# Sparse search attention: three maxima ahead of a branch, a small sum on another engine, value products one slot later

## The chip, the cores and the metric

The kernel runs on one core of one Trainium2 chip. A core has TensorE (PE, matrix products into PSUM), VectorE (DVE), ScalarE (ACT), GpSimd (POOL) and SyncE (SP, which issues the DMAs). Each engine takes its own instructions in order and waits at semaphores for the others. The metric is the device time of one execution, in microseconds; the time given is the median of three runs.

## The reference, cut to what matters

The program is two transformer-like layers. Only the second layer's sparse attention is touched. For 8 batches, 16 heads, 512 queries and 512 keys it computes

```python
scores = jnp.einsum('bhqd,bhkd->bhqk', Q, K) / np.sqrt(d)
k_keep = int(s * (1.0 - SPARSITY))            # 51 of 512
vals, idx = jax.lax.top_k(scores, k_keep)
sparse = jnp.zeros((n, s)).at[rows, idx].set(vals)
attn = jax.nn.softmax(sparse, axis=-1)
out = jnp.einsum('bhqk,bhkd->bhqd', attn, V)
```

So for each row of 512 scores the kernel needs the 51st largest score (the threshold), the largest score (for the softmax), and then the products with V of the kept and of the dropped columns.

## The kernel before, in words

`search_attention` works on **groups** of 16 tiles (4 heads x 4 blocks of 128 queries; a tile is 128 queries x 512 keys). There are 32 groups. One pass of the loop body, here called a **step**, has 16 **slots** (`for s in range(SLOTS)`), and in each step the engines work on different groups at once: scores and first counts of a new group, the search of the one before, the final selection of the one before that, and the output of the third and fourth back. The order within a slot is written out by hand in each engine's `emit`; the engines meet through semaphores alone.

- **TensorE** (L1229 to L1317): per slot, the fresh score tiles of the slot (L1253, into the two banks of `cb`, 16 tiles over slots 1 to 12 by the table `FINALS`), a product for the mask of kept columns (L1272, into `g_p`), and two for the exponentials (L1281, L1282, into `h_p`). Four times a step `values` (L1230) does eight products with V (L1238, L1241). In slot 0 it turns the flags of rows that the search could not settle into one row (L1259, L1260), after a wait for `fail`. L1292 and L1299 rebuild the score rows of one tile per row for a second try (`score_v`).
- **VectorE** (L1469 on): per slot, the eight largest of a tile of already thresholded scores (`eight`, L1397, in `middle`), the copy of the fresh scores (`copy`, L1383) and the mask (`masks`, L1467). In front of that: flags (L1494, L1495), `largest` (L1501), eight of `score_v` (L1508), then a register load of the flags and a branch (L1509, L1510). `middle` is laid out twice: with tests of each tile's flag for the rare step in which one is raised, and, in the `Else`, without. Behind slot 12: the threshold is picked (L1517 to L1529), written with the largest score into `stat` (L1533, L1535), split in three bf16 parts (L1542 to L1548), and then mask 13, `finish` and masks 14 and 15.
- **ScalarE** (L1323 on): per slot, three counts of scores above a level (`tally`, L1333, L1337) and one exponential (L1353). In slot 14 it counts `score_v` (L1358).
- **GpSimd** (L1066 on): products of the count's signs with the scores (`under`, L1088), which `eight` reads, the updates of the levels (`update`), `choose` (L1121) once a step, `join` (L1157), and `close` (L1165), whose last result `fail` the flag product of TensorE waits for.

## Time and profile before

| what | us |
|---|---|
| median of three runs | 3785.1 (3782.34 to 3807.63) |
| the profiled execution | 3788.73 |
| its span in the trace | 3786.9 |
| first to last flag test of the search, in the span | 1152.6 to 2881.5 |
| a step of the search without a raised flag | about 54.7 |

The trace of one execution can be read by engine and line. A row of the timeline has the start from the span's begin, the duration, the engine, the line, what it writes and reads and, in brackets, how long the engine sat idle before it and what ended that. PEclk is the granted TensorE clock as a share of 2.4 GHz. 28 of the 31 steps between the first and the last flag test have no raised flag; three have one or two tiles that go through the slow path of L1412 to L1424.

### The profile page before, as it was taken

To read this page: it belongs to the slowest core of one execution; us is meant where nothing else is said; L and a number is where in the kernel's file an instruction comes from. 1 tells how busy PE (TensorE), PEld (TensorE's weight loads), DVE (VectorE), ACT (ScalarE), POOL (GpSimd) and SP (SyncE) were. 2 spreads that over 40 slices of the span, in tenths; PEclk is the share of its full clock that TensorE was granted. 3 is DMA by queue.
4 is the path that set the end of the run, shared out by engine and by line. 5 is a ranking of instruction groups with operands and counts; after the bars stand their busy time and mean duration, and the time that the engine had idled before them with its cause. 6 is when DMAs were issued, how large, how long until landed. Compare 5 with 4: busy or idle time off the path is not lost. (4 is left out here: it accounts for less than half of the span.)

```text
span 3786.9 us, 66963 instructions
## 1 busy us (share of the span) xinstructions
PE 2863.0 (76%) x16367; PEld 1178.5 (31%) x16367; DVE 2358.1 (62%) x5178; ACT 2118.6 (56%) x4614; POOL 1160.6 (31%) x2620
## 2 busy tenths in 40 slices
PE   6888877997734775777777778777777747888878
PEld 4665655775510111111111111111111421222234
DVE  3454553334536777777787777778776425777745
ACT  2444432332358775778777787777773223666620
POOL 0000000001017664666656666665663010000000
PEclk8888888998655665655555655665566655999987
DMA  2000000000731100000100100100100062111100
GB/s 55 2 2 2 2 2 23 1 0 4 227 116 30 31 26 22 26 24 27 31 21 26 31 20 26 31 26 21 31 22 16 1 195 68 50 49 42 45 9 23
DMA packets 132826, 133.44 MB, mean 35 GB/s; under 512 B 16872, under 2 KB 115464, under 8 KB 132432
## 3 DMA queue, kind: packets, MB, share of 16 engines
q1 hardware_dynamic: 132432, 129.49, 11.9%
q14 instruction: 306, 2.51, 0.2%
q8 instruction: 88, 1.44, 0.2%
HBM read 73.73 MB, written 54.53 MB: 34 GB/s over the span
## 5 line engine op out<-in xcount | busy, mean ns | idle before, releaser
L1333 ACT ACTIVATE se_junk<-se_score,se_nt 128x512 bf16<-128x512 f32 x1024 | 725.9, 713 | 111.9 <-DVE se_score L1383 54.3
L1088 POOL TENSOR_TENSOR se_work<-se_side,se_score 128x512 f32<-128x512 bf16 x512 | 588.5, 1164 | 228.7 <-DVE se_ext L1397 189.6
L1353 ACT ACTIVATE se_w<-se_h_p 128x512 f32<-128x512 f32 x512 | 300.9, 588 | 396.0 <-PE se_h_p L1282 395.6
L1272 PE MATMUL se_g_p<-se_stack_q,se_stack_k 54*128 54x512 bf16 x512 | 289.0, 564 | 304.0 <-DVE se_drop L1467 299.3
L1467 DVE TENSOR_SCALAR se_drop<-se_g_p 128x512 bf16<-128x512 f32 x512 | 352.3, 688 | 162.3 <-PE se_g_p L1272 156.5
L1383 DVE TENSOR_SCALAR_CACHE_REDUCE se_score<-se_cb 128x512 f32<-128x512 f32 x512 | 346.9, 679 | 161.6 <-PE se_cb L1253 154.2
L1397 DVE MAX8 se_ext<-se_work 128x8 f32<-128x512 f32 x512 | 351.2, 687 | 96.7 <-issue 96.7
L1787 DVE TENSOR_REDUCE dn_stat<-dn_s_p 128x1 f32<-128x512 f32 x512 | 324.4, 684 | 132.9 <-PE dn_s_p L1729 129.6
L1337 ACT ACTIVATE se_side<-se_score,se_level 128x512 bf16<-128x512 f32 x512 | 362.4, 713 | 3.5 <-POOL se_level L1110 2.5
L1281 PE MATMUL se_h_p<-se_drop,se_neg_i 128*128 128x512 bf16 x512 | 291.3, 569 | 63.7 <-ACT se_w L1353 62.9
L1767 ACT ACTIVATE dn_e<-dn_h_p 128x1024 f32<-128x1024 f32 x256 | 252.5, 1023 | 149.8 <-PE dn_h_p L1720 146.4
L1253 PE MATMUL se_cb<-se_score_k,se_score_q 48*128 48x512 bf16 x512 | 275.6, 585 | 70.2 <-DVE se_score L1383 37.3
L1282 PE MATMUL se_h_p<-se_stack_q,se_stack_k 54*128 54x512 bf16 x512 | 288.7, 564 | 0.0
L1729 PE MATMUL dn_s_p<-dn_stack_k,dn_stack_q 48*128 48x512 bf16 x512 | 194.6, 417 | 94.0 <-DVE dn_stat L1787 57.3
L1238 PE MATMUL se_u_p<-se_w,se_vq 128*32 128x512 f32 x1024 | 246.5, 1056 | 0.7 <-ACT se_w L1353 0.7
L1272 PEld LDWEIGHTS se_g_p<-se_stack_q,se_stack_k 54*128 54x128 bf16 x512 | 53.0, 104 | 526.8 <-DVE se_drop L1467 445.1
L1955 POOL COPY li_hs<-h2T 128x512 f32<-128x512 f32 (+1 forms) x8 | 4.9, 622 | 643.4 <-POOLq L2207 544.8
L1333 ACT ACTIVATION_READ_ACCUMULATOR se_junk<-se_score,se_nt 128x1 f32 x1024 | 196.7, 192 | 0.0
L1708 PE MATMUL dn_u_p<-dn_e,dn_vq 128*32 128x512 f32 x1024 | 147.7, 651 | 6.7 <-ACT dn_e L1767 6.7
L1281 PEld LDWEIGHTS se_h_p<-se_drop,se_neg_i 128*128 128x128 bf16 x512 | 52.7, 103 | 317.3 <-ACT se_w L1353 175.5
L2049 ACT ACTIVATE ge_act<-ge_up_p 128x1024 f32<-128x1024 f32 x64 | 65.5, 1024 | 147.5 <-PE ge_up_p L2005 147.4
L2147 DVE SCALAR_TENSOR_TENSOR ge_acc<-ge_out_p,ge_share,ge_acc 128x128 f32<-128x128 f32 x224 | 64.7, 344 | 117.0 <-PE ge_out_p L2018 117.0
(346 smaller groups left out, 4949.3 us busy)
## 6 DMA issues: line engine op xcount, KB each, us to landing
parts<-ps_part SPq DMA_DIRECT2D x144, 128.0 KB, 2.3
se_stack_k<-parts SPq DMA_DIRECT2D x128, 96.0 KB, 2.6
parts<-pd_part SPq DMA_DIRECT2D x96, 128.0 KB, 2.4
v_store<-ps_v SPq DMA_DIRECT2D x8, 1024.0 KB, 4.5
se_vq<-v_store SPq DMA_DIRECT2D x32, 256.0 KB, 2.7
v_store<-pd_v SPq DMA_DIRECT2D x8, 1024.0 KB, 4.9
dn_vq<-v_store SPq DMA_DIRECT2D x32, 256.0 KB, 2.6
se_score_q<-parts SPq DMA_DIRECT2D x64, 96.0 KB, 2.3
```

The source lines that it names most:

```text
L1088: pool.tensor_tensor(work[:, j % 8, :], side[:, j, :], score[:, (r - back) % 2, j, :], ALU.mult).then_inc(s_wk, 1)
L1253: pe.matmul(cb[:, tile % 2, :], score_q[rows_of(i), r % 2, i // 2, t * P:(t + 1) * P], score_k[rows_of(i), r % 2, i // 2, :], start=True, ...
L1272: pe.matmul(g_p[:, :], stack_k[rows_of(i, STAT), q, SIDE_MASK, i // 2, at], stack_q[rows_of(i, STAT), q, i // 2, :], start=True, stop=True ...
L1281: pe.matmul(h_p[:, :], neg_i[:, :], drop[:, ch % 2, i, :], start=True, stop=False)
L1282: pe.matmul(h_p[:, :], stack_k[rows_of(i, STAT), q, SIDE_EXP, i // 2, at], stack_q[rows_of(i, STAT), q, i // 2, :], start=False, stop=True ...
L1333: act.activation(junk[:, n % 2, :], score[:, p, col, :], ACT.Sign, bias=nt[:, p, col:col + 1], accum_out=cs[:, p, rnd, col:col + 1]).then_ ...
L1337: act.activation(side[:, col, :], score[:, p, col, :], ACT.Sign, bias=level[:, p, col:col + 1], scale=-1.0, accum_out=cs[:, p, rnd, col:co ...
L1353: act.activation(w[:, ch % 2, i, :], h_p[:, :], ACT.Exp).then_inc(s_exp, 1)
L1383: dve.tensor_scalar(score[:, p, j, :], cb[:, j % 2, :], 1.0, LOW, ALU.mult, ALU.max, accum_out=rmax[:, p, j:j + 1]).then_inc(s_cf[j % 2], 1)
L1397: dve.max(ext[:, q, j, 1:9], work[:, j % 8, :]).then_inc(s_fin, 1)
L1467: dve.tensor_scalar(drop[:, ch % 2, i, :], g_p[:, :], 0.0, None, ALU.is_lt).then_inc(s_mk, 1)
L1787: dve.tensor_reduce(stat[:, r % 2, t, i:i + 1], s_p[:, n % 2, :], AX.X, ALU.max, negate=True).then_inc(s_max[n % 2], 1)
```

## The change

Three edits. `largest` and the second half of `stat` go from VectorE to GpSimd's `choose`, and the factor -0.5 of the threshold is folded into `solved` and `plain`, so that one VectorE operation writes the first half of `stat`. Three of the sixteen `eight` are issued in front of the register load and the branch. Each `values` of TensorE is issued one slot later, behind that slot's fresh scores.

```diff
-        thr_all = sb("thr_all", [P, TILES])
+        AHEAD = 3
-        OLD, NEW = 42, 11
+        OLD, NEW = 45, 11
...
                     def choose():
                         wait(pool, s_cnt, COUNTS * g)
+                        for k in range(2):
+                            wait(pool, s_cf[k], TILES // 2 * g)
...
                         did(pool.tensor_scalar(low[:, par, :], nt[:, par, :], 0.0, None, ALU.is_ge))
+                        at = (r - 1) % QUADS * TILES
+                        did(pool.tensor_tensor(largest[:, :], rmax[:, par, :], m.mean[:, batch(1), at:at + TILES], ALU.add))
+                        wait(pool, s_fl, g - 2)
+                        wait_own()
+                        did(pool.tensor_scalar(stat[:, par, :, :, 1].rearrange("p t i -> p i t"),
+                                               largest[:, :].rearrange("p (i t) -> p i t", t=TB), 0.0, -1.0, ALU.max, ALU.mult))
                         did(pool.tensor_scalar(ext[:, par, 0:TILES, 0], nt[:, par, :], -1.0, None, ALU.mult))
...
-                        did(pool.tensor_tensor(solved[:, par, :], sel[:, :], ok_v[:, 0:1].to_broadcast([P, TILES]), ALU.mult))
-                        wait_own()
-                        did(pool.tensor_scalar(plain[:, par, :], solved[:, par, :], -1.0, 1.0, ALU.mult, ALU.add))
-                        wait_own()
-                        did(pool.tensor_tensor(fail[:, par, :], wide[:, :], plain[:, par, :], ALU.mult), s_cfin)
+                        did(pool.tensor_tensor(picked[:, :], sel[:, :], ok_v[:, 0:1].to_broadcast([P, TILES]), ALU.mult))
+                        wait_own()
+                        did(pool.tensor_scalar(solved[:, par, :], picked[:, :], -0.5, None, ALU.mult))
+                        did(pool.tensor_scalar(plain[:, par, :], picked[:, :], 0.5, -0.5, ALU.mult, ALU.add))
+                        wait_own()
+                        did(pool.tensor_tensor(fail[:, par, :], wide[:, :], picked[:, :], ALU.subtract), s_cfin)
...
+                        if s == LAG + 3 and ends(g):
+                            values(TB - 1, 4)
+                        lag_back, lag_k = late(s - 1)
+                        if s and keys(g, lag_back) and lag_k % QUAD == 2 and lag_k >= QUAD:
+                            values(lag_k // QUAD - 1, lag_back)
                         if finals(g) and s == 0:
...
-                        if s == LAG + 2 and ends(g):
-                            values(TB - 1, 4)
...
-                            if i == 2 and ch >= 1:
-                                values(ch - 1, back)
...
-                            eight(tile)
+                            if tile >= AHEAD:
+                                eight(g, q, tile)
...
-                        wait_own()
                         for k in range(2):
                             wait(dve, s_cf[k], TILES // 2 * (g - 1))
-                        at = (r - 2) % QUADS * TILES
-                        did(dve.tensor_tensor(largest[:, :], rmax[:, q, :], m.mean[:, batch(2), at:at + TILES], ALU.add))
-                        wait_own()
...
                         dve.max(ext[:, q, TILES, 1:9], score_v[:, :]).then_inc(s_fin, 1)
+                        for j in range(AHEAD):
+                            eight(g, q, j)
                         any_flag = dve.value_load(flags[0:1, 0:1], min_val=0, max_val=2 * P)
...
-                        did(dve.scalar_tensor_tensor(thr_all[:, :], solved[:, q, :], thr[:, TILES:], thr_plain[:, :], ALU.mult, ALU.add))
-                        wait_own()
...
-                        dve.tensor_scalar(stat[:, q, :, :, 0].rearrange("p t i -> p i t"), thr_all[:, :].rearrange("p (i t) -> p i t", t=TB),
-                                          -0.5, None, ALU.mult).then_inc(s_sel, 1)
-                        dve.tensor_scalar(stat[:, q, :, :, 1].rearrange("p t i -> p i t"), largest[:, :].rearrange("p (i t) -> p i t", t=TB),
-                                          0.0, -1.0, ALU.max, ALU.mult).then_inc(s_sel, 1)
+                        did(dve.scalar_tensor_tensor(stat[:, q, :, :, 0].rearrange("p t i -> p i t"), by_head(solved[:, q, :]), thr[:, TILES:],
+                                                     by_head(thr_plain[:, :]), ALU.mult, ALU.add))
```

**TensorE, slots 3 and 4 of a step.** `se_cb` are fresh scores, `se_u_p` the products with V, `se_g_p` the mask's product, `se_h_p` the exponential's. Before:

```order
L1253 MATMUL se_cb<-se_score_k,se_score_q 128x512 x2
L1238 MATMUL se_u_p<-se_w,se_vq 32x512 x4
L1241 MATMUL se_u_p<-se_drop,se_vpq 32x512 x4
L278 REGISTER_ALU
L1272 MATMUL se_g_p<-se_stack_q,se_stack_k 128x512
L1281 MATMUL se_h_p<-se_drop,se_neg_i 128x512
L1282 MATMUL se_h_p<-se_stack_q,se_stack_k 128x512
L278 REGISTER_ALU
L1253 MATMUL se_cb<-se_score_k,se_score_q 128x512
L278 REGISTER_ALU
L1272 MATMUL se_g_p<-se_stack_q,se_stack_k 128x512
```

With the change (its lines have other numbers):

```order
L1262 MATMUL se_cb<-se_score_k,se_score_q 128x512 x2
L278 REGISTER_ALU
L1284 MATMUL se_g_p<-se_stack_q,se_stack_k 128x512
L1293 MATMUL se_h_p<-se_drop,se_neg_i 128x512
L1294 MATMUL se_h_p<-se_stack_q,se_stack_k 128x512
L278 REGISTER_ALU
L1262 MATMUL se_cb<-se_score_k,se_score_q 128x512
L1247 MATMUL se_u_p<-se_w,se_vq 32x512 x4
L1250 MATMUL se_u_p<-se_drop,se_vpq 32x512 x4
L278 REGISTER_ALU
L1284 MATMUL se_g_p<-se_stack_q,se_stack_k 128x512
```

The products with V now stand behind slot 3's mask and exponential products and behind slot 4's score. In slots 1 and 9 they only change places with that slot's fresh scores (one tile in slot 1, two in slot 9); in slot 13, which has no scores, they change places with the rebuilding of `score_v` (L1299).

**VectorE, front of a step.** `se_flags` are the flags, `se_ext` the eights. Before:

```order
L1495 TENSOR_REDUCE se_flags<-se_db 1x1
L278 ISA
L278 REGISTER_ALU x2
L1501 ISA
L1501 TENSOR_TENSOR se_largest<-se_rmax,mean 128x16
L278 REGISTER_ALU
L1508 MAX se_ext<-se_score_v 128x8
L1509 TENSOR_LOAD se_flags
L1509 ISA x2
L1510 COMPARE_AND_BRANCH
L278 ISA
L1397 MAX se_ext<-se_work 128x8
```

With the change:

```order
L1506 TENSOR_REDUCE se_flags<-se_db 1x1
L278 ISA
L278 REGISTER_ALU
L1515 MAX se_ext<-se_score_v 128x8
L278 ISA
L1400 MAX se_ext<-se_work 128x8
L278 REGISTER_ALU
L1400 MAX se_ext<-se_work 128x8
L278 REGISTER_ALU
L1400 MAX se_ext<-se_work 128x8
L1518 TENSOR_LOAD se_flags
L1518 ISA x2
```

The sum is gone and three maxima stand between the one of `score_v` and the register load (the branch, L1519, is the next row); behind the branch the first tile now begins with its copy.

## Rows read from the trace of the kernel before

**Rows 1.** The windows view: one step, then the whole search; columns in the first line.

```profile
core 0: us, PE busy (x) PEld busy (x) DVE busy (x) ACT busy (x) POOL busy (x), PEclk, DMA share, GB/s
1820.20:1875.00 54.80, 42.45 (x139) 9.53 (x138) 42.03 (x93) 43.35 (x116) 34.79 (x81) 0.56 0.09 26
1152.60:2881.50 1728.90, 1263.35 (x4124) 287.40 (x4123) 1313.80 (x2870) 1315.48 (x3494) 1076.57 (x2468) 0.58 0.09 25
```

**Rows 2.** The page, costliest groups: busy us, mean ns, idle before, what ended it.

```profile
L1353 ACT ACTIVATE se_w<-se_h_p 128x512 f32<-128x512 f32 x512 | 300.9, 588 | 396.0 <-PE se_h_p L1282 395.6
L1272 PE MATMUL se_g_p<-se_stack_q,se_stack_k 54*128 54x512 bf16 x512 | 289.0, 564 | 304.0 <-DVE se_drop L1467 299.3
```

**Rows 3.** The timeline of DVE, front of a step: start, us, instruction, [idle before].

```profile
1820.30 0.15 DVE L1495 TENSOR_REDUCE se_flags<-se_db 1x1 int32<-1x16 f32 x1
1820.85 1.17 DVE L1501 TENSOR_TENSOR se_largest<-se_rmax,mean 128x16 f32<-128x16 f32 x1 [0.40 <-DVE se_flags L1495]
1822.31 0.69 DVE L1508 MAX8 se_ext<-se_score_v 128x8 f32<-128x512 f32 x1 [0.29 <-DVE se_largest L1501]
1826.05 0.69 DVE L1397 MAX8 se_ext<-se_work 128x8 f32<-128x512 f32 x1 [3.05 <-issue]
1826.66 0.67 DVE L1383 TENSOR_SCALAR_CACHE_REDUCE se_score<-se_cb 128x512 f32<-128x512 f32 x1
...
1827.26 0.69 DVE L1467 TENSOR_SCALAR se_drop<-se_g_p 128x512 bf16<-128x512 f32 x1
```

**Rows 4.** One source line in 1936:1937, a step with a flag: DVE’s sequencer.

```profile
L1431 DVEq TENSOR_LOAD <-se_flags x1: 313/313/313, 1936.4 to 1936.4; - x1
```

**Rows 5.** The timeline of DVE in that step.

```profile
1935.85 0.69 DVE L1383 TENSOR_SCALAR_CACHE_REDUCE se_score<-se_cb 128x512 f32<-128x512 f32 x1 [0.89 <-DVEq L1435]
...
1937.07 0.68 DVE L1397 MAX8 se_ext<-se_work 128x8 f32<-128x512 f32 x1
```

**Rows 6.** The timeline of PE in the step of rows 3.

```profile
1828.00 0.61 PE L1272 MATMUL se_g_p<-se_stack_q,se_stack_k 54*128 54x512 bf16 x1 [3.01 <-DVE se_drop L1467]
...
1830.47 1.93 PE L1238 MATMUL se_u_p<-se_w,se_vq 128*32 128x512 f32 x8
...
1832.77 0.60 PE L1272 MATMUL se_g_p<-se_stack_q,se_stack_k 54*128 54x512 bf16 x1
...
1834.67 0.63 PE L1272 MATMUL se_g_p<-se_stack_q,se_stack_k 54*128 54x512 bf16 x1
```

**Rows 7.** The timeline of ACT in that step.

```profile
1834.49 0.60 ACT L1353 ACTIVATE se_w<-se_h_p 128x512 f32<-128x512 f32 x1 [1.97 <-PE se_h_p L1282]
...
1837.10 0.57 ACT L1353 ACTIVATE se_w<-se_h_p 128x512 f32<-128x512 f32 x1
```

**Rows 8.** The timeline of DVE in that step, around slot 9.

```profile
1849.37 0.69 DVE L1383 TENSOR_SCALAR_CACHE_REDUCE se_score<-se_cb 128x512 f32<-128x512 f32 x1 [2.81 <-PE se_cb L1253]
...
1851.19 0.69 DVE L1467 TENSOR_SCALAR se_drop<-se_g_p 128x512 bf16<-128x512 f32 x1
```

**Rows 9.** The timeline of DVE, tail of the step before.

```profile
1808.62 1.09 DVE L1529 SCALAR_TENSOR_TENSOR se_thr_all<-se_solved,se_thr,se_thr_plain 128x16 f32<-128x16 f32 x1
1809.74 1.09 DVE L1533 TENSOR_SCALAR se_stat<-se_thr_all 128x16 f32<-128x16 f32 x1
...
1811.83 0.69 DVE L1467 TENSOR_SCALAR se_drop<-se_g_p 128x512 bf16<-128x512 f32 x1
```

**Rows 10.** The timeline of POOL beside that tail.

```profile
1807.39 3.41 POOL L1088 TENSOR_TENSOR se_work<-se_side,se_score 128x512 f32<-128x512 bf16 x3
```

**Rows 11.** One source line over the span: the cast that follows in the tail.

```profile
L1542 DVE CAST se_stat_part<-se_stat x32: 195/197/1030, 1188.5 to 2912.8; 128x32 bf16<-128x32 f32 x32
```

**Rows 12.** The timeline of POOL: end of one step, middle of the next.

```profile
1818.01 0.21 POOL L1179 TENSOR_SCALAR se_plain<-se_solved 128x16 f32<-128x16 f32 x1 [0.20 <-POOL se_solved L1177]
...
1857.92 1.15 POOL L1161 TENSOR_TENSOR se_q_sel<-se_q_sel 112x512 bf16<-112x512 bf16 x1 [1.34 <-DVE se_q_sel L1451]
```

**Rows 13.** Groups by line, POOL: a small strided operation.

```profile
L1155 POOL TENSOR_SCALAR se_ext<-se_nt 128x16 f32<-128x16 f32 x32 | 9.1, 284 | 0.0
```

More of the change, by code:

```diff
@@ L1384, in copy, with eight @@
                                       accum_out=rmax[:, p, j:j + 1]).then_inc(s_cf[j % 2], 1)
+                def eight(g, q, j):
+                    wait(dve, s_wk, TILES * (g - 2) + j + 1)
+                    carry()
+                    dve.max(ext[:, q, j, 1:9], work[:, j % 8, :]).then_inc(s_fin, 1)
                 def middle(g, r, batch, general):
@@ L1391, in middle @@
                     base = (TILES + 1) * (g - 2)
-                    def eight(j):
-                        wait(dve, s_wk, TILES * (g - 2) + j + 1)
-                        carry()
-                        dve.max(ext[:, q, j, 1:9], work[:, j % 8, :]).then_inc(s_fin, 1)
                     def take_out(j):
@@ L1490, in wait_own @@
                         def wait_own():
-                            wait(dve, s_sel, 11 * (g - 2) + n[0])
+                            wait(dve, s_sel, 8 * (g - 2) + n[0])
                         o = used(dve, g, "flag")
@@ L1528, in emit @@
                         wait_own()
-                        did(dve.scalar_tensor_tensor(thr_all[:, :], solved[:, q, :], thr[:, TILES:], thr_plain[:, :], ALU.mult, ALU.add))
-                        wait_own()
                         st, sr = stat[:, q, :, :, :], stat_rest[:, :, :, :]
+                        by_head = lambda x: x.rearrange("p (i t) -> p i t", t=TB)
                         wait(dve, s_fl, g - 3)
-                        dve.tensor_scalar(stat[:, q, :, :, 0].rearrange("p t i -> p i t"), thr_all[:, :].rearrange("p (i t) -> p i t", t=TB),
-                                          -0.5, None, ALU.mult).then_inc(s_sel, 1)
-                        dve.tensor_scalar(stat[:, q, :, :, 1].rearrange("p t i -> p i t"), largest[:, :].rearrange("p (i t) -> p i t", t=TB),
-                                          0.0, -1.0, ALU.max, ALU.mult).then_inc(s_sel, 1)
-                        n[0] += 2
+                        did(dve.scalar_tensor_tensor(stat[:, q, :, :, 0].rearrange("p t i -> p i t"), by_head(solved[:, q, :]), thr[:, TILES:],
+                                                     by_head(thr_plain[:, :]), ALU.mult, ALU.add))
                         wait_own()
```

## The prediction

> **What bounds the kernel now.** I read the windows first, then the page's costliest groups for idle time, then one step engine by engine in the timeline. The search runs from 1152.6 to 2881.5 us of the span, 31 steps between the first flag test and the last, and a step without a raised flag takes 54.8 us in which no engine is busy for more than 43.4: ScalarE 43.35, TensorE 42.45, VectorE 42.03, GpSimd 34.79 [rows 1]. So no engine's sum is the bound; a ring of waits is. ScalarE's exponential stands idle for TensorE's `h_p`, 396 us in the whole run, and TensorE's mask product for VectorE's mask, 304 us [rows 2]. The ring, as I follow it: flags, largest, eight of `score_v`, branch, first copy and mask on VectorE; mask and exponential products on TensorE; exponentials on ScalarE; around again for each slot; then VectorE's threshold tail, mask 13, its exponential, ScalarE's count of `score_v`, GpSimd's `close`, and the next flags. All engines meet at that last point, so whatever is taken out of the ring between two flag tests shortens the step, and the rest only moves idle time. TensorE's clock is granted at 0.56 to 0.58 [rows 1], so mostly at its lower level, 1.2 GHz.
>
> **Front of the branch.** Before, the reduction of the flags starts at 1820.30, `largest` at 1820.85, the eight of `score_v` at 1822.31, and the first instruction behind the branch at 1826.05: 3.74 us behind that eight, 3.05 of them idle with nothing released [rows 3]. In the step with a raised flag the sequencer starts the register load of the second tile at 1936.4, while the copy that began at 1935.85 still runs and before the eight that precedes the load has begun (1937.07) [rows 4, 5]. So VectorE's sequencer works ahead of its engine, and what stands in front of the far branch runs while the branch is on its way.
> With `largest` gone, the eight of `score_v` can start between 1820.85 (where `largest` did) and 1821.14 (0.29 later, what it waited behind `largest`'s end); I take 1821.14, because the same waits on other semaphores still stand there. Each hoisted eight costs the sequencer 0.28 us (two instructions, mask and eight, in the 0.55 from 1935.85 to 1936.4 [rows 4, 5]), so the target of the branch begins at 1821.14 + 0.83 + 3.74 = 1825.71, and what begins there is now the first copy, which began at 1826.66: 0.95 earlier. Bounds: 1.24 with 1820.85; and if the load waits until the third eight starts, three pitches of 0.61 (from eight to copy, rows 3) take the place of 0.83: 1826.71, or 0.05 later than before. By the Trainium skill (TensorE: Matmul & The Clock Gate, the table at its head) VectorE's queue is a strict FIFO of 8; by that four maxima fit and the 0.95 stands, though the rows show only two instructions waiting. The hoisted eights themselves find their products ready, since GpSimd makes the first three in the step before.
> The mask behind that copy releases TensorE's product of slot 2 at 1828.00, after 3.01 us of idle [rows 3, 6]. It comes 0.95 earlier, and the mask product of slot 4 (1834.67 [rows 6]), with the same matmuls between, at 1833.72.
>
> **Values one slot on.** Before, eight value products stand ahead of slot 3's mask product: they begin at 1830.47, it at 1832.77 [rows 6], so 2.30 us, and slot 3's exponential starts 1.72 behind it at 1834.49, after 1.97 of idle; slot 4's exponential cannot come before 1837.10, three counts later [rows 7]. After, slot 3's goes ahead of the values, and slot 4's is released by its own product: 1833.72 + 1.72 = 1835.44, 1.66 earlier. From there to slot 8 ScalarE has no idle time before an exponential, so 1.66 is carried on. In slot 9 the copy waits 2.81 for fresh scores behind the values, and the mask follows at 1851.19 [rows 8]; with the scores in front the copy's wait goes, but the values now stand before slot 9's mask product, so the mask waits instead and the exponential of slot 9 still has the values before it. I count no second gain there. Front and values together: 1.7 us up to VectorE's rebuilding of the query rows in slot 11. Bounds: 0.95 (the values give nothing), 2.8 (the whole wait of slot 9's copy goes).
> In slot 1 and 13 the moved values stand beside idle time: in slot 1 TensorE afterwards waits for the mask anyhow (the 3.01 above), and in slot 13 mask 13 stands behind VectorE's tail. If that cover were gone, either would cost up to 2.30.
>
> **The tail.** The sum of durations says that `thr_all` (1.09 and 0.03) and the second `stat` (0.2) are saved, 1.3 us. I do not believe it. These operations of 16 columns last 1.09 each because GpSimd is in three products of 3.41 us from 1807.39 to 1810.80 [rows 9, 10]: the tensor_scalar of 1809.74 ends at 1810.83, right behind the third. In another step the cast that follows has lasted 1.030 instead of 0.197 [rows 11]. So the next operation in line is held in place of the removed one, the block ends when it did, and two operations of about 0.2 less follow it: 0.3 us with their rounding. The Trainium skill (SBUF — State Buffer, Who interferes with whom) says that a VectorE instruction with two SBUF inputs, or a copy, cast or tensor_scalar in a 2-port mode, is fully blocked by GpSimd's instruction; by that rule the removed operation is no saving while the products run, and the rows agree; without it the tail would give 1.3.
>
> **GpSimd.** `choose` gets a sum and a strided tensor_scalar, the second like the one of 284 ns [rows 13], with a wait of 0.20 between them as in `close` [rows 12]: about 0.7 in all. `join` behind it has 1.34 us of idle before VectorE's rebuilt rows [rows 12]; these now come 1.7 earlier, and `choose` starts earlier too, by 0.9 to 1.6 with ScalarE and the eights, so between 0 and 0.2 shows; I take 0.2. In `close` the results take three links as before, but one operation more is issued between: 0.16 on the way to `fail`. Bounds: 0.16 and 0.9. The DMAs move with TensorE and have no shorter notice: the value loads wait for the last values of slot 4 and have till slot 9, and behind them on SyncE's queue stand only the loads of the next scores, which wait for the rebuilt scores of slot 12 anyhow.
>
> **Sum.** 1.7 + 0.3 - 0.36 = 1.64 us a step; 31 steps, those with raised flags counted alike, since two thirds of it (`largest`, values) is there too: 51 us. The profiled execution took 3788.7, 3.6 above the median of 3785.1; 3788.7 - 51 = 3737.7, against the median **3734**.
>
> **Rivals.**
> - *The tail runs clear of GpSimd's products.* `join` and VectorE both move, and if the three products shift by half a block VectorE slips through: 1.3 instead of 0.3, `choose` hidden. 3.0 a step, 93 us, 3692. For it: the cast's median of 0.197 [rows 11] shows that the operations behind the third product run free. Against: products and tail both follow from the same rebuilt rows, so they move together. Chance 0.2.
> - *The change does not do what it says: the wait is kept.* VectorE's load waits for the hoisted maxima, so the front gives -0.05, or the values give nothing because they only stand before another product that is waited for. 0.65 a step, 20 us, 3765. For it: mask 9 does wait. Against: rows 4. Chance 0.2.
> - *Slower: the fresh scores hold up the values.* TensorE is in order. Slot 4's score may start only when the copy of slot 3's first tile has freed its bank, slot 9's second only when slot 8's copy has; before, the values filled that time. It decides where VectorE is later than TensorE's last exponential product of the slot, which I see about 1.0 us from true in slot 4. If VectorE lags by one slot of its own (eight, copy, mask at 0.61, so 1.8) in both places, 3.6 are lost against 1.64 won: 2.0 a step, 61 us, 3846. Chance 0.07.
> - My forecast keeps 0.53.
>
> **Range and chances.** A range of 3690 to 3770 takes in the forecast with its bounds (0.8 to 2.5 a step), both milder rivals, and leaves out the slower one and the tails. One per cent, 38 us, is about what a measurement can tell here, as the three runs spread over 25. It takes 1.2 us a step: 0.47 of the forecast and the first rival lie beyond it, 0.67; within it the second and the rest of the forecast, 0.26; slower by more, 0.07.
>
> **What would show it.** VectorE's idle before the branch's first instruction down from 3.05 to about 2, with the three eights at 0.6 pitch in front; first copy about 5.4 behind the flags' reduction (6.36 before); slot 9's copy without its 2.81 and the mask there waiting for `g_p`; the cast of the tail at 1.0 instead of 0.2; idle before `join` near 0; a step of 53. If the cast stays at 0.2 and the step is under 52, the first rival was right; a register load that starts with the third eight is the second; scores of slot 4 or 9 that wait for VectorE's copies with TensorE idle, the third.

## The result, and the profile after

The changed kernel takes 3677.28 us (median of four runs, 3675.26 to 3680.19) against 3784.68 for the kernel before: ratio 0.9704, 95% interval 0.9672 to 0.9736, so 107 us less, where 51 were forecast and 95 was the edge of the range. The sign was right, and so were the mechanisms at the front and in the tail; the place where the moved values pay was not, and the front was sized too small.

The profiled execution took 3680.19, its span is 3678.4. The windows view, one step without a raised flag and then the search (columns as in [rows 1]):

```profile
2199.96:2251.48 51.52, 42.40 (x136) 10.27 (x138) 40.85 (x90) 43.53 (x116) 35.49 (x84) 0.53 0.09 28
1145.74:2774.96 1629.22, 1215.06 (x4049) 290.90 (x4123) 1283.84 (x2777) 1318.80 (x3494) 1098.20 (x2561) 0.59 0.10 27
```

The search went from 1728.90 [rows 1] to 1629.22: 99.7 of the 108.5 us by which the span is shorter. ScalarE is as busy as before (1318.8 against 1315.5) and GpSimd a little busier; TensorE has 48 us less and VectorE 30 less (`largest` took 1.17 a step [rows 3]). What went is mostly waiting. The page's costliest groups, idle time last:

```profile
L1363 ACT ACTIVATE se_w<-se_h_p 128x512 f32<-128x512 f32 x512 | 300.9, 588 | 308.3 <-PE se_h_p L1294 308.1
L1284 PE MATMUL se_g_p<-se_stack_q,se_stack_k 54*128 54x512 bf16 x512 | 286.1, 559 | 186.7 <-DVE se_drop L1478 181.4
```

Against [rows 2], ScalarE waits 88 us less for `h_p` and TensorE 117 less for VectorE's mask. VectorE's timeline at the front of that step:

```profile
2200.04 0.15 DVE L1506 TENSOR_REDUCE se_flags<-se_db 1x1 int32<-1x16 f32 x1
2200.68 0.70 DVE L1515 MAX8 se_ext<-se_score_v 128x8 f32<-128x512 f32 x1 [0.49 <-DVE se_flags L1506]
2201.29 1.86 DVE L1400 MAX8 se_ext<-se_work 128x8 f32<-128x512 f32 x3
2204.98 0.69 DVE L1393 TENSOR_SCALAR_CACHE_REDUCE se_score<-se_cb 128x512 f32<-128x512 f32 x1 [1.83 <-PE se_cb L1262]
```

The first copy comes 4.94 behind the reduction of the flags, 6.36 in [rows 3]; the idle time before it is 1.83 instead of 3.05. (The profile puts this wait down to fresh scores; but the scores that this copy reads are made within 1 us of the flags, and in e2 below the same wait, 1.96 in the median, is put down to nothing. So it is the branch.) TensorE and then VectorE around slot 9:

```profile
2223.05 1.06 PE L1262 MATMUL se_cb<-se_score_k,se_score_q 48*128 48x512 bf16 x2
2224.04 1.93 PE L1247 MATMUL se_u_p<-se_w,se_vq 128*32 128x512 f32 x8
2225.74 0.65 PE L1250 MATMUL se_u_p<-se_drop,se_vpq 128*32 128x512 bf16 x4
2226.33 0.60 PE L1284 MATMUL se_g_p<-se_stack_q,se_stack_k 54*128 54x512 bf16 x1
```

```profile
2223.85 0.69 DVE L1393 TENSOR_SCALAR_CACHE_REDUCE se_score<-se_cb 128x512 f32<-128x512 f32 x1 [0.30 <-PE se_cb L1262]
2224.47 0.69 DVE L1400 MAX8 se_ext<-se_work 128x8 f32<-128x512 f32 x1
2225.07 0.67 DVE L1393 TENSOR_SCALAR_CACHE_REDUCE se_score<-se_cb 128x512 f32<-128x512 f32 x1
2227.06 0.69 DVE L1478 TENSOR_SCALAR se_drop<-se_g_p 128x512 bf16<-128x512 f32 x1 [1.30 <-PE se_g_p L1284]
```

The copy's wait of 2.81 [rows 8] is 0.30, and copy, eight, copy now run beside the values; the mask waits 1.30 for them, but starts with its product. Before, those three operations stood behind the values, and the mask 1.82 behind the copy [rows 8]. GpSimd before `join`, and its three products; then VectorE's tail beside them:

```profile
2231.80 2.29 POOL L1088 TENSOR_TENSOR se_work<-se_side,se_score 128x512 f32<-128x512 bf16 x2
2234.37 1.16 POOL L1169 TENSOR_TENSOR se_q_sel<-se_q_sel 112x512 bf16<-112x512 bf16 x1 [0.29 <-DVE se_q_sel L1462]
...
2238.63 3.41 POOL L1088 TENSOR_TENSOR se_work<-se_side,se_score 128x512 f32<-128x512 bf16 x3
```

```profile
2238.99 0.84 DVE L1536 TENSOR_TENSOR se_thr_plain<-se_thr,se_plain 128x16 f32<-128x16 f32 x1
2239.87 1.09 DVE L1541 SCALAR_TENSOR_TENSOR se_stat<-se_solved,se_thr,se_thr_plain 128x16 f32<-128x16 f32 x1
2240.99 1.10 DVE L1547 CAST se_stat_part<-se_stat 128x32 bf16<-128x32 f32 x1
2242.13 0.19 DVE L1549 TENSOR_TENSOR se_stat_rest<-se_stat,se_stat_part 128x32 f32<-128x32 f32 x1
2242.35 0.20 DVE L1551 CAST se_stat_part<-se_stat_rest 128x32 bf16<-128x32 f32 x1
2242.58 0.26 DVE L1553 TENSOR_TENSOR se_stat_part<-se_stat_rest,se_stat_part 128x32 bf16<-128x32 f32 x1
2242.85 0.69 DVE L1478 TENSOR_SCALAR se_drop<-se_g_p 128x512 bf16<-128x512 f32 x1
```

Three VectorE operations end just behind the three ends of GpSimd's products (2239.79, 2240.91, 2242.04), and the cast is one of them: 1.10 instead of 0.197 [rows 11]. That is the tail as forecast, and 11 of the 23 steps counted below have it. In the other 12 VectorE is ahead of the three products; the first operations run free and later ones are held. One such step, where the products begin at 1816.18:

```profile
1815.68 0.17 DVE L1536 TENSOR_TENSOR se_thr_plain<-se_thr,se_plain 128x16 f32<-128x16 f32 x1
...
1816.19 1.21 DVE L1547 CAST se_stat_part<-se_stat 128x32 bf16<-128x32 f32 x1
1817.43 1.08 DVE L1549 TENSOR_TENSOR se_stat_rest<-se_stat,se_stat_part 128x32 f32<-128x32 f32 x1
1818.55 1.09 DVE L1551 CAST se_stat_part<-se_stat_rest 128x32 bf16<-128x32 f32 x1
...
1819.88 0.69 DVE L1478 TENSOR_SCALAR se_drop<-se_g_p 128x512 bf16<-128x512 f32 x1
```

Mask 13 starts 1.04 behind the last product before, 0.74 in the 11 steps, 0.28 in eight of the 12, and in four at its end or ahead of it.

Below, times within a step are medians over the 23 steps from the fourth to the 29th without a raised flag, counted from the flags' cast. Before and after: first copy 6.44 and 5.14; exponential of slot 4 16.77 and 14.33; of slot 9 30.97 and 28.46; slot 9's copy 29.28 and 24.53, its mask 31.10 and 27.74; rebuilt query rows 36.38 and 32.20; `join` 37.85 and 34.83; mask 13 46.56 and 42.89; next flags 54.81 and 51.50.

One of these medians misleads. After the change the query rows come at 31.9 to 32.2 in 12 steps, the ones with VectorE ahead of the products, and at 32.9 to 34.1 in the other 11; the median of 32.20 is the last of the first group, the mean is 32.72 (36.50 before). The two groups are two levels of TensorE's granted clock: over 28 to 32 us from the flags it is 0.90 to 1.00 in the 12 and 0.50 in the 11, and the mean step is 51.02 and 51.96.

### The profile page after: what moved, and what is told of

It is laid out like the page before. It is cut to its first block and busy times, and to the rows that moved or that the text cites. A ratio compares the mean times of both kernels' runs of the same rounds, so it can differ in the third digit from the quotient of the medians.

```text
span 3678.4 us, 66798 instructions
## 1 busy us (share of the span) xinstructions
PE 2804.4 (76%) x16288; PEld 1176.2 (32%) x16367; DVE 2326.9 (63%) x5082; ACT 2122.1 (58%) x4614; POOL 1183.0 (32%) x2716
## 5 line engine op out<-in xcount | busy, mean ns | idle before, releaser
L1262 PE MATMUL se_cb<-se_score_k,se_score_q 48*128 48x512 bf16 x512 | 266.3, 564 | 67.2 <-DVE se_score L1393 34.5
L1293 PE MATMUL se_h_p<-se_drop,se_neg_i 128*128 128x512 bf16 x433 | 243.9, 563 | 44.9 <-ACT se_w L1363 42.9
L1293 PEld LDWEIGHTS se_h_p<-se_drop,se_neg_i 128*128 128x128 bf16 x512 | 52.6, 103 | 292.7 <-ACT se_w L1363 185.4
```

Of the source, the lines that this page charges most:

```text
L1262: pe.matmul(cb[:, tile % 2, :], score_q[rows_of(i), r % 2, i // 2, t * P:(t + 1) * P], score_k[rows_of(i), r % 2, i // 2, :], start=True, ...
L1293: pe.matmul(h_p[:, :], neg_i[:, :], drop[:, ch % 2, i, :], start=True, stop=False)
```

## The experiments

The search time is the window from first to last flag test in the profiled execution. The rest of the program, which no kernel touches, spanned 2048 to 2083 us there, so the search tells more than the total; it is one execution's, and the changed kernel and the five that came out like it lie between 1625.7 and 1629.3. Each ratio is to runs of the kernel before made beside that kernel's.

| kernel | median us | ratio to before, 95% | search | step |
|---|---|---|---|---|
| before | 3784.7 | | 1728.9 | 54.81 |
| hoisting alone (e2) | 3783.5 | 1.0004 (0.9979 to 1.003) | 1726.7 | 54.99 |
| `largest` alone (e5) | 3744.9 | 0.9905 (0.9867 to 0.9942) | 1684.9 | 53.51 |
| hoisting and `largest` (e13) | 3738.9 | 0.9875 (0.9827 to 0.9923) | 1673.5 | 53.13 |
| values alone (e1) | 3735.8 | 0.9855 (0.9815 to 0.9894) | 1680.8 | 53.21 |
| slot 9's values alone (e9) | 3754.5 | 0.9918 (0.9889 to 0.9947) | 1707.0 | 54.57 |
| slot 4's alone (e15) | 3779.7 | 0.9977 (0.9951 to 1.0002) | 1715.1 | 54.40 |
| slot 13's alone (e16) | 3787.2 | 1.0003 (0.9972 to 1.0035) | 1726.1 | 54.70 |
| changed | 3677.3 | 0.9704 (0.9672 to 0.9736) | 1629.2 | 51.50 |
| without hoisting (e6) | 3688.3 | 0.9736 (0.9702 to 0.9771) | 1644.8 | 52.51 |
| slot 9's values back (e3) | 3716.6 | 0.9819 (0.9791 to 0.9846) | 1654.0 | 52.38 |
| slot 4's back (e4) | 3692.2 | 0.9744 (0.9707 to 0.978) | 1626.5 | 51.30 |
| slot 13's back (e14) | 3682.6 | 0.975 (0.969 to 0.9809) | 1626.2 | 51.24 |
| slots 1, 4, 13 back (e17) | 3706.2 | 0.9779 (0.9754 to 0.9804) | 1641.2 | 51.86 |
| `largest` in `close` (e7) | 3672.6 | 0.9695 (0.9659 to 0.9731) | 1629.3 | 51.50 |
| the same, slot 13's back (e18) | 3685.8 | 0.9735 (0.9709 to 0.9762) | 1626.2 | 51.27 |
| tail operation back (e8) | 3689.2 | 0.9738 (0.9703 to 0.9773) | 1625.7 | 51.13 |
| `join` first (e10) | 3742.3 | 0.9886 (0.9835 to 0.9936) | 1679.9 | 53.22 |
| `join` first, `largest` in `close` (e11) | 3744.0 | 0.9883 (0.9829 to 0.9937) | 1689.1 | 53.78 |
| six hoisted (e12) | 3705.5 | 0.9755 (0.9704 to 0.9805) | 1643.9 | 51.78 |

**The values (e1, e9, e15, e16 on the kernel before; e3, e4, e14, e17 on the changed one).** e1 moves all of them:

```diff
-                        if s == LAG + 2 and ends(g):
-                            values(TB - 1, 4)
...
-                            if i == 2 and ch >= 1:
-                                values(ch - 1, back)
...
+                        if s == LAG + 3 and ends(g):
+                            values(TB - 1, 4)
+                        lag_back, lag_k = late(s - 1)
+                        if s and keys(g, lag_back) and lag_k % QUAD == 2 and lag_k >= QUAD:
+                            values(lag_k // QUAD - 1, lag_back)
```

e15 moves only the lines with `LAG`; e9 only slot 9's, with the old lines kept for the rest (e16 in the same way with 10 and chunk 1; e17 is e9's edit on top of e13):

```diff
-                            if i == 2 and ch >= 1:
+                            if i == 2 and ch >= 2:
...
+                        lag_back, lag_k = late(s - 1)
+                        if s and keys(g, lag_back) and lag_k == 6:
+                            values(0, lag_back)
```

e3 takes slot 9's back (e14 slot 13's in the same way; e4 the lines with `LAG`):

```diff
-                        if s and keys(g, lag_back) and lag_k % QUAD == 2 and lag_k >= QUAD:
+                        if s and keys(g, lag_back) and lag_k % QUAD == 2 and lag_k > 6:
...
+                            if i == 2 and ch == 1:
+                                values(0, back)
```

> The kernel before with the four groups of value products one slot on and nothing else. Theory W (the gain sits in slot 9: VectorE's copy, eight, copy, which stood behind the values there, now run beside them): slot 9's copy loses its 2.8 us of wait, the mask of slot 9 and all after it come 2 us or more earlier, and the whole is 50 to 75 us faster than before (about 2 us a step). Rival F (the front of the branch opens the step, and the values only move a wait, as the prediction had it): 0 to 25 us faster.

> The changed kernel with only the values of slot 9 put back where they stood, at the end of slot 8, ahead of slot 9's fresh scores. Theory W: slot 9's copy waits 2 us or more for its scores again, the mask of slot 9 comes 1.5 to 2.3 us later, and the run takes 40 to 70 us more than the changed kernel (3715 to 3750). Rival F: under 15 us more (3675 to 3692).

> The changed kernel with only the last values of a group put back to slot 3, behind slot 3's scores and ahead of its mask product. Theory W: the mask of slot 3 and the exponential of slot 3 come 2.3 us later again, the mask product of slot 4 hardly moves, and since ScalarE has three counts between exponentials the delay of slot 4's exponential is 0.5 to 2 us; 10 to 35 us more than the changed kernel. Rival F (the value products' place is worth nothing): within 10 us of it.

> The kernel before with only one of the four values of a step moved: slot 9's, from the end of slot 8 to behind slot 9's fresh scores. All four moved took 1.59 off the step of 54.81 (search 1729 to 1681). Theory W (the gain of the move is VectorE's copy, eight, copy running beside slot 9's values): the step falls to 53.2 to 53.6, search about 1685 to 1690, total about 3741. Rival S (slot 4's and slot 13's places carry it, as the prediction had it for slot 4): the step stays at 54.3 or more, total 3770 or more.

> The changed kernel with only slot 13's values back ahead of the rebuilding of score_v. Theory V (that move gains, by 0.7: before, the rebuilding stood behind the values and began 0.76 after GpSimd's join had ended; in the changed kernel it begins 0.06 after): rebuilding and threshold tail 0.4 to 0.9 later, step 51.9 to 52.4, total 3690 to 3705. The prediction's account (the move costs and gives nothing, cover on both sides): step 51.5, total 3677.

> The kernel before with only the last values moved, from slot 3 to slot 4. The prediction's account: slot 4's exponential 0.7 earlier (16.77 to 16.1) and that carried to the end of ScalarE's row in slot 8; Theory H agrees here, since in the kernel before VectorE's eights still stand in the row. The difference is at the end: if slots 9 to 13 hand it on, step 54.1, total about 3765; if their old places eat it (VectorE's copies wait for the scores behind the values), step 54.6 or more, total 3780.

> The kernel before with only slot 13's values moved behind the rebuilding of score_v. Theory V: the rebuilding starts with join's end, 0.7 earlier, and VectorE's threshold tail with it as far as GpSimd's products let it: step 54.1 to 54.6, total 3760 to 3778. The prediction's account: step 54.8, total 3785.

> The changed kernel with the values of slots 1, 4 and 13 back at their old places: front, largest, and slot 9's values alone. So far, in search time from first to last flag test: before 1729, front and largest 1674, the changed kernel 1629; slot 9 back alone cost 25, slot 4 or 13 back alone nothing. If slot 9's place carries what the values give behind the new front, the search is 1629 to 1640, step 51.3 to 51.8, total 3677 to 3690. If slots 4 and 13 stand in for each other (either alone suffices), it is 1645 to 1655, step 52.0 to 52.4, total 3695 to 3715.

e1: the four moves together give 48.1 of search; slot 9's copy comes 3.17 earlier and its mask 1.78. Theory W's total holds at its low end, its 2 us at the mask not quite. e3: Theory W's total holds at its low end too, but the mask of slot 9 is 0.86 later, not 1.5 to 2.3.

Slot 9: taken back from the changed kernel it costs 24.8 us of search, added to front and `largest` (e13 to e17) it gives 32.3, alone 21.9. In e3 slot 9's copy comes at 26.78 instead of 24.53, the mask at 28.60 instead of 27.74, the query rows at 33.90 instead of 32.20 (in the mean 33.83 and 32.72), while its exponential stays (28.49 and 28.46): the gain runs through VectorE, not ScalarE. In e9 VectorE's wait goes too:

```profile
2279.79 0.69 DVE L1386 TENSOR_SCALAR_CACHE_REDUCE se_score<-se_cb 128x512 f32<-128x512 f32 x1 [0.70 <-PE se_cb L1253]
...
2283.00 0.69 DVE L1470 TENSOR_SCALAR se_drop<-se_g_p 128x512 bf16<-128x512 f32 x1 [1.30 <-PE se_g_p L1275]
```

Yet of 2.32 at the copy and 0.94 at the mask only 0.43 reach the query rows and 0.23 the step in the median. The mean step is 0.67 shorter, as eight of the 23 steps are 1.3 to 2.3 shorter and the other fifteen at most 0.6; why these eight is not traced. The step is Rival S's, the total neither theory's: alone, slot 9 pays 21.9 of the 32.3 that it adds behind the new front. Slot 4's place does what the prediction said when it is alone (exponential of slot 4 16.06, 0.71 earlier), but of that 0.41 reach the step, between the two expectations, and the interval of the total takes in no change at all. In the changed kernel it is worth nothing: with it back (e4), that exponential still comes at 14.29, and the total's 15 more lie outside the search. Slot 13's is worth nothing either way: the rebuilding of `score_v` starts 0.59 later in e14, but mask 13 at 42.92 as before, since GpSimd's products hold the tail; Theory V falls. e17 lies between its two expectations, 12.0 of search from the changed kernel. It differs from e4 in slots 1 and 13 alone, and by 14.7; since slot 13 back costs nothing, most of this points at slot 1, by itself or with 13.

**Front and `largest` (e2, e5, e6, e12, e13).** e2 is the kernel before with the hoisting alone:

```diff
                         for _ in range(FINALS[s]):
-                            eight(tile)
+                            if tile >= AHEAD:
+                                eight(g, q, tile)
...
                         dve.max(ext[:, q, TILES, 1:9], score_v[:, :]).then_inc(s_fin, 1)
+                        for j in range(AHEAD):
+                            eight(g, q, j)
```

e13 is the changed kernel with e1's edit undone, e5 with that and no hoisting. e6, and e12 with a 6, change one number:

```diff
-        AHEAD = 3
+        AHEAD = 0
```

> The kernel before with three eights ahead of the branch and nothing else; largest stays on VectorE. Both theories expect the eights to run while the branch is fetched: the idle time before the branch's first instruction falls from 3.05 to 1.2 to 2.1 us, and the copy behind it starts 0 to 0.1 us (if each hoisted eight costs the sequencer 0.2 us) or 0.25 us earlier to later. Theory W: since the first copy hardly moves, the run is within 15 us of before. Rival F: 25 us or more faster.

> The kernel before with one of the three edits: largest and stat move to GpSimd and the factor is folded, no maximum is hoisted, the values stay at their old places. The search of before is 1729 us from first to last flag test, of the changed kernel 1629; the values alone took 48 off that sum, the hoisting alone 2. Theory M (the missing half is the sum itself: VectorE's eight of score_v, and with it the branch, starts 1.37 us earlier as in the changed kernel, and the first copy and mask behind the branch keep all of it): first copy about 5.1 behind the flags' cast (6.44 before), step about 53.4, search about 1685, total about 3742. Theory I (the parts only pay together: the slot 9 values keep VectorE waiting, so an earlier front is eaten by a longer wait of slot 9's copy): first copy 5.1 all the same, but slot 9's mask less than 0.5 earlier, step 54.4, search 1715, total about 3772.

> The changed kernel with no maximum in front of the branch. If the hoisting is worth what the prediction's clause on the sequencer makes of it (each hoisted eight costs 0.28 instead of 0.61), the first copy moves from 5.14 to about 5.5 behind the flags' cast, the step from 51.5 to 51.9, total about +11 on 3677. If the register load waits for the hoisted eights (as the hoisting alone suggested: its first copy came at 6.53 against 6.44), the first copy stays at 5.1; the eights of slots 1 to 3 come back between copy and mask, which delays the mask of slot 2 by up to 0.6: step 51.5 to 52.1, total 3677 to 3695.

> The changed kernel with six eights ahead of the branch instead of three. Without any the step was 52.51, with three 51.50. If the register load and the branch are fetched while the eights run (the sequencer ahead of its engine), the idle time in front of the first copy, now about 2.1, shrinks to 0.3 and the copy stays at 5.1 behind the flags' cast; eights of slots 4 to 6 go from the row, step 51.2 to 51.5, since ScalarE sets the pace there; total about 3670. If the load must wait until a queue of VectorE has room, the branch comes later by up to three pitches of 0.61, copy at 6.0 to 7.0, step 52.0 to 53.0, total about 3700 to 3720.

> The changed kernel with all four values back at their old places: front and largest alone. Theory H (the two hoisted eights that the prediction did not count, those of slots 2 and 3, take 1.2 us out of VectorE's row ahead of slot 4, so front and largest give the exponential of slot 4 its whole 2.4 without any move of values): exponential of slot 4 at 14.3 behind the flags' cast, copy of slot 9 at about 27, step 52.4 to 52.9 (the values then give 0.9 to 1.4 in slots 9 and 13), total about 3715. The prediction's account (front 0.95, the rest from the values in slot 4): exponential of slot 4 at 15.8, step 53.5, total about 3745.

VectorE's timeline of e6 and of e12, from the eight of `score_v` to the first instruction behind the branch:

```profile
2214.94 0.69 DVE L1515 MAX8 se_ext<-se_score_v 128x8 f32<-128x512 f32 x1 [0.48 <-DVE se_flags L1506]
2218.58 0.69 DVE L1400 MAX8 se_ext<-se_work 128x8 f32<-128x512 f32 x1 [2.95 <-issue]
```

```profile
2222.61 0.69 DVE L1515 MAX8 se_ext<-se_score_v 128x8 f32<-128x512 f32 x1 [0.49 <-DVE se_flags L1506]
2223.23 3.64 DVE L1400 MAX8 se_ext<-se_work 128x8 f32<-128x512 f32 x6
2227.84 0.69 DVE L1393 TENSOR_SCALAR_CACHE_REDUCE se_score<-se_cb 128x512 f32<-128x512 f32 x1 [0.97 <-issue]
```

In the medians the branch's first instruction comes 3.67 behind that eight with none hoisted, 4.42 with three, 5.04 with six: 0.25 and 0.21 for each, not 0.61 (VectorE's pitch). The sequencer's own rows say the same, first of the changed kernel's step above, then of e12's:

```profile
L1518 DVEq TENSOR_LOAD <-se_flags x1: 308/308/308, 2201.4 to 2201.4; - x1
```

```profile
L1518 DVEq TENSOR_LOAD <-se_flags x1: 305/305/305, 2223.9 to 2223.9; - x1
```

The load starts 0.1 behind the start of the first of three maxima, and 0.7 behind that of the first of six, with four yet to start. It does so in all 23 steps (0.07 to 0.09 and 0.71 to 1.07), so it does not wait for them. By the Trainium skill (TensorE: Matmul & The Clock Gate, the table at its head) VectorE's queue takes 8; the trace agrees as far as four waiting ones go. In e12 neither expectation came, though its total lies in the second's range: the copy is 0.62 later, the search 15 longer. In e6 the total fits both expectations and the step neither; the first copy (4.99) is nearer to the second, but its reason, a load that waits, is not so. `largest` alone gives 44.0 (Theory M: 1.45 at the first copy, 1.41 in slot 8, 1.29 a step), hoisting alone 2.2, on top of `largest` 11.4, on top of `largest` and values 15.6. It does not bring the first copy forward (4.99 without in e5 and e6, 5.08 in e13, 5.14 in the changed kernel); what it takes out are the eights of slots 2 and 3 from the row behind, and in the means the exponential of slot 4 comes 0.41 earlier from e5 to e13 and 0.57 from e6 to the changed kernel. Why that gives nothing without `largest` (e2, where the mask of slot 2 is 0.31 later) is not traced. In e13 the exponential of slot 4 came at 15.32, between Theory H (14.3) and the prediction's account (15.8): both fall.

**GpSimd and the tail (e7, e8, e10, e11, e18).**

e7 moves the two new operations from `choose` to the head of `close` (e18 does that too, with slot 13's values back):

```diff
                     def close():
+                        at = (r - 1) % QUADS * TILES
+                        did(pool.tensor_tensor(largest[:, :], rmax[:, par, :], m.mean[:, batch(1), at:at + TILES], ALU.add))
+                        wait(pool, s_fl, g - 2)
+                        wait_own()
+                        did(pool.tensor_scalar(stat[:, par, :, :, 1].rearrange("p t i -> p i t"),
+                                               largest[:, :].rearrange("p (i t) -> p i t", t=TB), 0.0, -1.0, ALU.max, ALU.mult))
```

e8 puts one VectorE operation back into the tail:

```diff
-                        did(dve.scalar_tensor_tensor(stat[:, q, :, :, 0].rearrange("p t i -> p i t"), by_head(solved[:, q, :]), thr[:, TILES:],
-                                                     by_head(thr_plain[:, :]), ALU.mult, ALU.add))
+                        did(dve.scalar_tensor_tensor(thr_all[:, :], solved[:, q, :], thr[:, TILES:], thr_plain[:, :], ALU.mult, ALU.add))
+                        wait_own()
+                        did(dve.tensor_scalar(stat[:, q, :, :, 0].rearrange("p t i -> p i t"), by_head(thr_all[:, :]), 1.0, None, ALU.mult))
```

e10 changes GpSimd's order; e11 does both, this and e7's:

```diff
-                    unders((1, 2), 1)
                     if counts(g):
                         join()
+                    unders((1, 2), 1)
```

> The changed kernel with GpSimd's two new operations (largest, second half of stat) moved from choose to the front of close, ahead of its wait for the counts of score_v, where GpSimd is idle. Theory J (GpSimd's join is late by choose since q_sel comes 4.2 earlier and join only 3.0): join 0.7 to 1.1 us earlier, the three products and VectorE's tail with it, step 50.6 to 50.9, search 1605 to 1612, total about 3655. Rival (join is not what the tail waits for, or the two operations cost the same in close): step 51.5, total 3677; slower by up to 0.7 a step if close's chain pays for them.

> The changed kernel with one small VectorE operation of 128x16 put back into the tail (the threshold is written to thr_all and copied from there to stat). Theory L (GpSimd's three products hold VectorE's small operations, one at each product's end, and the tail ends just behind the third): the operation put back takes the held place of the cast, the tail ends about 0.2 to 0.3 later: step 51.7 to 51.8, total about 3686. Rival (sum of durations): 1.1 a step, 52.6, total about 3712.

> The changed kernel with GpSimd's join put ahead of the two products for the eights 1 and 2 that stand between choose and join; nothing else. In the changed kernel GpSimd is without a pause from the start of choose to the end of the block of three products, and VectorE's tail ends 0.3 behind that block. Theory G (GpSimd's chain, choose, two products, join, two products more, is now what the tail waits for): join and score_v's rebuilding come 1.5 to 2.2 earlier; but the two products follow join, so the block ends when it did and VectorE's tail, if it still ends with the block, gains nothing: between 0 and 0.5 a step. Rival (join itself is what the tail waits for): tail, mask 13 and flags 1.5 earlier, step 50.0, search about 1583, total about 3631.

> The one before, and with largest and the second half of stat in close as well, which took 0.7 out of GpSimd's run up to join. Theory G: GpSimd's whole block 0.7 to 1.2 earlier, mask 13 with it, the next flags 0 to 0.7 earlier (what TensorE's lower clock in the tail took back when largest alone was moved): step 50.8 to 51.5, total 3655 to 3677. Rival as there: step 50.0 or less, total about 3630.

> A version that might be ahead of both: the changed kernel with largest and the second half of stat in close (join 0.44 earlier, mask 13 at the same time only because TensorE was granted 0.53 instead of 0.60 there) and with slot 13's values back ahead of the rebuilding (granted clock 0.9 to 1.0 from 38 to 42 us behind the flags, step 51.24). If GpSimd's chain up to the block sets the tail and the clock took the gain: step 50.4 to 50.9, search 1600 to 1615, total about 3655. If not: as the changed kernel, 51.2 to 51.5, total 3670 to 3680.

e8: the operation put back costs nothing that the search shows (1625.7), so the 1.1 of the rival doesn't come, nor Theory L's 0.2 to 0.3; three operations are held as before, but in 17 of the 23 steps not the first three. e7: `join` is 0.44 earlier, the step and the search are the same, as its rival had it; e18 the same again. e10: both of its expectations fall; it is 51 us slower in the search, and e11, with `largest` in `close` too, 60, where both fall as well. VectorE's tail and GpSimd's products in one step of e10:

```profile
2115.44 1.75 DVE L1526 TENSOR_TENSOR se_pick<-se_ranks,se_count 128x153 f32<-128x153 f32 x1
...
2119.49 0.19 DVE L1549 TENSOR_TENSOR se_stat_rest<-se_stat,se_stat_part 128x32 f32<-128x32 f32 x1
2119.72 1.05 DVE L1551 CAST se_stat_part<-se_stat_rest 128x32 bf16<-128x32 f32 x1
2120.80 1.10 DVE L1553 TENSOR_TENSOR se_stat_part<-se_stat_rest,se_stat_part 128x32 bf16<-128x32 f32 x1
2121.81 0.68 DVE L1478 TENSOR_SCALAR se_drop<-se_g_p 128x512 bf16<-128x512 f32 x1
```

```profile
2114.73 2.28 POOL L1088 TENSOR_TENSOR se_work<-se_side,se_score 128x512 f32<-128x512 bf16 x2
2117.10 0.20 POOL L1095 TENSOR_SCALAR se_err<-se_cs 128x8 f32<-128x8 f32 x1
...
2119.54 3.41 POOL L1088 TENSOR_TENSOR se_work<-se_side,se_score 128x512 f32<-128x512 bf16 x3 [0.35 <-issue]
```

The two products that stood ahead of `join` now meet `pick`, which lasts 1.75 instead of 0.35 and ends with them, and the three meet two more operations. Mask 13, which reads PSUM, starts while the third product still runs and lasts its usual 0.68, so the block does not itself end the tail; it holds one small operation for each product that meets one. Five of the 23 steps are like this; in the other 18 the three products meet three operations, and mask 13 follows the block by 0.28. In the means mask 13 is 1.76 late against the changed kernel: `join` is 0.15 earlier, and from `join` to mask 13 it takes 9.93 instead of 8.03. So the loss is made in the tail, where `pick` alone is 1.3 longer. (The medians show 1.2 of it at the query rows already, 33.39 against 32.20, but that is the median named above; the means differ by 0.46. Over 28 to 32 us the granted clock averaged 0.62 there and 0.74 in the changed kernel.)

No run is ahead of the changed kernel beyond the intervals.

## Why the prediction was wrong

**The values: the step that failed is "I count no second gain there".** The prediction asked in slot 9 when the exponential comes, found the values still ahead of it, and stopped. That part is right (e3, e9). But VectorE's row leads on from slot 9's mask to the query rows, `join` and the tail, and from this row the values took copy, eight and copy. The 0.7 that it put on slot 4 instead shows alone at the exponential (e15), with 0.41 in the step, and is redundant in the changed kernel (e4). So 0.75 a step, 23 us, were forecast for the values; they gave 44.3 on top of the front (e13 to changed), 32.3 of it from slot 9. The remaining 12.0 (slots 1, 4, 13) are not traced to one slot: 4 and 13 taken back singly cost nothing, e4 against e17 points at slot 1, and slot 1 was not tried by itself.

**The front was mis-sized.** Front, tail and GpSimd were 0.95 + 0.3 - 0.36 = 0.89 a step, 28 us; e13 gave 55.4, 1.67 in a median step and 2.6 to 3.2 in the three with a flag (77.5, 63.5, 64.7 before; 74.7, 60.3, 62.1 in e13). The mechanism was right: the eight of `score_v` moved 1.37 up (1.17 forecast, 1.46 the bound) and a hoisted eight costs 0.25 (0.28 forecast). Together the first copy came 1.30 earlier in the changed kernel, 1.36 in e13, just over its bound of 1.24. GpSimd's 0.36 was not paid: in e13 query rows and `join` both come 1.46 earlier, the flags 1.67. The 1.36 at the copy and the tail's 0.3 make up that 1.67. The prediction also counted one of the three hoisted eights only; the two of slots 2 and 3 had no term, and give about 0.4 a step in the means (e5 to e13). Nor were its bounds added up: they make 0.35 to 2.94 a step and not 0.8 to 2.5; the search fell by 3.2 a step, outside of both.

**The tail was right with the new front**: in e13 the cast is held in all 23 steps and mask 13 is 0.30 nearer to the block, as forecast. In the changed kernel that is so in 11 steps; in the other 12 more is gained than the 0.3. The number held follows the products, not the operations, so putting one back costs nothing (e8). **GpSimd in the changed kernel was not right**: 0.2 was to show before `join`. In the 11 steps with late query rows `join` follows them by about 1.47, as before, and nothing shows; in the 12 with early ones by 2.34 to 2.96. In the mean the query rows come 3.78 earlier and `join` 3.17, so 0.6 shows. It costs nothing that can be seen: moving `largest` out of the way (e7) makes `join` 0.44 earlier and the step no shorter (at a median granted clock of 0.53 a step instead of 0.60, so a small gain may be hidden).

**The rivals.** The tail ran clear of the products only in part: 12 of the 23 steps gain there, and four have the cast at 0.20, the sign that was named. The rival's 93 us were nearer, but most of the time came from the front and from slot 9, so that is luck in the main. No wait was kept: the load starts with the first hoisted eight and not with the third. Scores that hold up the values do not show either: TensorE is not idle before slot 4's or slot 9's in any of the 23 steps, and fresh scores cost slot 9's copy 0.30, slot 4's none.

## What to carry to other kernels

When a wait is moved from one instruction to a later one on the same engine, count what then runs beside it, on the row that leads to the next meeting point, and not only the instruction that used to be late. Test a change of several parts by taking each back from the whole as well as by adding it alone: here slot 4's place paid alone (0.41 a step) and nothing in the whole, and hoisting the other way round. Look at the single steps before a median is explained: here one stood at the edge between two groups. Before moving GpSimd's long products, look which small VectorE operations they will then stand beside.

## What was not expected of the hardware

Steps of the same kernel follow TensorE's granted clock: of the 23 steps of the changed kernel two, at a mean of 0.50, take 52.6 and 52.9, and six, at 0.70, take 50.5 to 51.0. It differs by place: from 4 to 8 us behind the flags its mean was 0.65 before and 0.86 after, 0.76 in e13, 0.71 in e17 and 0.87 in e4. TensorE's timeline in slot 2 of a step of e4, then of e13, the same three products behind the wait for the mask:

```profile
1684.27 0.39 PE L1284 MATMUL se_g_p<-se_stack_q,se_stack_k 54*128 54x512 bf16 x1 [2.02 <-DVE se_drop L1478]
1684.58 0.39 PE L1293 MATMUL se_h_p<-se_drop,se_neg_i 128*128 128x512 bf16 x1
1684.90 0.39 PE L1294 MATMUL se_h_p<-se_stack_q,se_stack_k 54*128 54x512 bf16 x1
```

```profile
1707.06 0.61 PE L1281 MATMUL se_g_p<-se_stack_q,se_stack_k 54*128 54x512 bf16 x1 [1.75 <-DVE se_drop L1477]
1707.60 0.61 PE L1290 MATMUL se_h_p<-se_drop,se_neg_i 128*128 128x512 bf16 x1
1708.13 0.60 PE L1291 MATMUL se_h_p<-se_stack_q,se_stack_k 54*128 54x512 bf16 x1
```

At the upper level, 2.4 GHz (granted clock 1.00 over e4's rows), each takes 0.22 less than at the lower, 1.2 GHz (0.50 over e13's). Part of the 12 us above may be this; no run holds the clock fixed, so it stays open.
